# x loaded and the output stored in two halves of 1,024 columns a channel, each half of a buffer refilled by itself

### Which function is being tuned?

```python
mask = (jnp.arange(L) < length[:, None])          # B x L
u_m = x * mask[:, None, :]                        # B x H x L
K = 2 * real(sum_n Cs[h, n] * exp(dtA[h, n] * l)) # H x L
y = irfft(rfft(u_m, 2 * L) * rfft(K, 2 * L))[..., :L] + u_m * D[:, None]
out = x + y * mask[:, None, :]
```

### Which lines change?

Each 1 MB transfer of x and of the output becomes two of 512 KB. Every half has a semaphore of its own for loads. In step k SyncE now waits for both stores of channel k-1, loads only the second half of channel k+3, stores the first half of channel k as soon as its fourth chunk is written, waits for that store to land, and loads the first half of channel k+4 into its place, all ahead of the wait for the kernel table. The second half of the output is stored where the whole was before. TensorE asks for the first half ahead of groups 0 and 1, and for the second ahead of group 2.

```diff
--- before.py
+++ after.py
@@ -45,6 +45,7 @@
 PAR_ALL = 4
 TABLE_SLOTS = ((0,), (1,), (2,), (3, 4))
 LAST_STORES = 3
+HALVES = (slice(0, 1024), slice(1024, 2048))
 PAD_WRITES = 32
 Y_CREDIT = 4
 
@@ -175,7 +176,7 @@
         y_out = sem("y_out")
         k_written = sem("k_written")
         written = sem("written")
-        x_loaded = [sem(f"x_loaded{r}") for r in range(UNROLL)]
+        x_loaded = [[sem(f"x_loaded{r}{half}") for half in "ab"] for r in range(UNROLL)]
         t_loaded = [sem(f"t_loaded{r}") for r in range(UNROLL)]
 
 
@@ -304,7 +305,9 @@
             eng.dma_start(d_in[:, :], D.rearrange("(o h) -> o h", o=1)).then_inc(params_in, 16)
             eng.dma_start(len_i[:, :], lengths.rearrange("(b o) -> b o", o=1)).then_inc(len_in, 16)
             for h in range(UNROLL - 1):
-                eng.dma_start(x_sb[h][:, :], x[:, h, :]).then_inc(x_loaded[h], 16)
+                for half in range(2):
+                    eng.dma_start(x_sb[h][:, HALVES[half]], x[:, h, HALVES[half]]).then_inc(x_loaded[h][half], 16)
+            eng.dma_start(x_sb[UNROLL - 1][:, HALVES[0]], x[:, UNROLL - 1, HALVES[0]]).then_inc(x_loaded[UNROLL - 1][0], 16)
             eng.wait_ge(consts_ready, 1)
             for copy in range(2):
                 eng.dma_start(k_pad[:, copy, :, 0:P], zero[0:UNROLL, :, :]).then_inc(written, 16)
@@ -331,6 +334,10 @@
             def channel_of(tensor, h):
                 return tensor[:, bass.ds(h, 1), :].rearrange("b o l -> b (o l)")
 
+            def half_of(tensor, h, half):
+                halves = tensor.rearrange("b h (s l) -> b (h s) l", s=2)
+                return halves[:, bass.ds(h * 2 + half, 1), :].rearrange("b o l -> b (o l)")
+
             for h in range(2):
                 store_k(h, PROLOGUE_GROUPS.index((True, h)))
                 load_toeplitz(h, h)
@@ -338,15 +345,21 @@
             def step(k, u, q):
                 r = (u + 3) % UNROLL
                 if exists(k, 3) and not first(k):
-                    eng.wait_ge(written, k * 16 + PAD_WRITES)
-                    eng.dma_start(x_sb[r][:, :], channel_of(x, k + 3)).then_inc(x_loaded[r], 16)
+                    eng.wait_ge(written, k * 32 + PAD_WRITES)
+                    eng.dma_start(x_sb[r][:, HALVES[1]], channel_of(x, k + 3)[:, HALVES[1]]).then_inc(x_loaded[r][1], 16)
+                if not first(k):
+                    eng.wait_ge(y_out, k * 8 + (4 + Y_CREDIT))
+                    eng.dma_start(half_of(out, k, 0), x_sb[u][:, HALVES[0]]).then_inc(written, 16)
+                if exists(k, 4) and not first(k):
+                    eng.wait_ge(written, k * 32 + (16 + PAD_WRITES))
+                    eng.dma_start(x_sb[u][:, HALVES[0]], channel_of(x, k + 4)[:, HALVES[0]]).then_inc(x_loaded[u][0], 16)
                 if exists(k, 3):
                     store_k(r, group_no(k, 4))
                 if not first(k):
                     for d in range(4) if final(k) else (3,):
 
                         eng.wait_ge(y_out, y_no(k, d, True) + (Y_CREDIT + 1))
-                        cols = slice(CH * (4 + d) if final(k) and d > 0 else 0, CH * (5 + d))
+                        cols = slice(CH * (4 + d), CH * (5 + d)) if final(k) else HALVES[1]
                         eng.dma_start(channel_of(out, k)[:, cols], x_sb[u][:, cols]).then_inc(written, 16)
                 if exists(k, 3):
                     if not first(k):
@@ -354,7 +367,7 @@
                     load_toeplitz(k + 3, r)
 
             each_step(eng, step)
-            eng.wait_ge(written, (H + LAST_STORES) * 16 + PAD_WRITES)
+            eng.wait_ge(written, (2 * H + LAST_STORES) * 16 + PAD_WRITES)
 
 
         @block.gpsimd
@@ -841,7 +854,8 @@
                                [QL[:, r, i, 1:1 + n] for i in range(2)], False)
 
             eng.wait_ge(act_params, 1)
-            eng.wait_ge(x_loaded[0], 16)
+            for half in range(2):
+                eng.wait_ge(x_loaded[0][half], 16)
             for t, (is_matrices, i) in enumerate(PROLOGUE_GROUPS):
                 if is_matrices:
                     if i == 0:
@@ -885,8 +899,8 @@
 
                 def input_groups(d):
                     if exists(k, 2):
-                        if d == 0:
-                            eng.wait_ge(x_loaded[(u + 2) % UNROLL], 16 if first(k) else (quad + (u >= 2)) * 16 + 16)
+                        if d < 2:
+                            eng.wait_ge(x_loaded[(u + 2) % UNROLL][d], 16 if first(k) else (quad + (u >= 2)) * 16 + 16)
                         for g in INPUT_GROUPS[d]:
                             input_group(g, (u + 2) % UNROLL, group_no(k, g), group_no(pk, g) % 2)
```

### What does the profiler show before the change?

How to read it: one execution, slowest core, us unless ns; L and a number is a source line. 1 busy time by engine, 2 the same in 40 slices (tenths; PEclk the granted TensorE clock), 3 DMA queues, 4 the chain that set the end, 5 groups by cost and what they waited for, 6 DMA issues and landing times.

```text
span 1828.5 us, 44315 instructions
## 1 busy us (share of the span) xinstructions
PE 1719.5 (94%) x12164; PEld 1691.2 (92%) x12164; DVE 1291.0 (71%) x3538; ACT 977.4 (53%) x2965; POOL 747.2 (41%) x1538
## 2 busy tenths in 40 slices
PE   2999999999999999999999999999999999999998
PEld 1999999999999999999999999999999999999998
DVE  6677776777766777767777767777667767677774
ACT  2555555555555555555555555555555555555553
POOL 5434433444344344344344434433434443443430
PEclk9999999999999999999999999999999999999999
DMA  2354554545455545545545454554554555455553
GB/s 79 118 173 158 180 169 168 179 157 179 158 178 172 165 171 169 175 161 177 171 166 178 160 178 174 164 179 163 173 176 163 176 166 173 161 177 170 167 178 127
DMA packets 72103, 302.83 MB, mean 166 GB/s; under 512 B 5513, under 2 KB 39322, under 8 KB 39450
## 3 DMA queue, kind: packets, MB, share of 16 engines
q1 hardware_dynamic: 72090, 302.67, 50.0%
HBM read 167.90 MB, written 134.75 MB: 166 GB/s over the span
## 4 chain that ended last, share of the span: by engine, by line
DMA 47%; PE 39%; DVE 7%; issue 4%; ACT 2%; SPq 2%; DVEq 0%; POOL 0%; ACTq 0%; POOLq 0%
DMA x<-in_x 31%; PE ps_y L793 29%; DMA out<-x 16%; PE ps_split L819 7%; PE ps_state L864 3%; DVE x L755 2%; DVE toeplitz_proj_k L685 1%; SPq L316 1%; ACT toeplitz_proj_k L487 1%; DVE red L570 1%; ACT state L521 1%; PE ps_split L811 0%; DVE lam_s L679 0%; DVE lam_f L677 0%; SPq L342 0%
## 5 line engine op out<-in xcount | busy, mean ns | idle before, releaser
L793 PE MATMUL ps_y<-readout_decay,state 128*128 128x384 f32 (+1 forms) x2688 | 659.2, 353 | 3.0 <-DVE state L748 2.9
L292 POOL TENSOR_TENSOR readout_decay<-fold,lam_s 128x128 fp32r<-128x128 f32 x254 | 98.2, 409 | 947.4 <-PE ps_y L793 947.4
L521 ACT ACTIVATE state<-ps_state 128x128 fp32r<-128x128 f32 x896 | 247.7, 276 | 384.7 <-PE ps_state L864 375.3
L755 DVE COPY_PREDICATED x<-mask,ps_y 128x256 f32<-128x256 uint8 x1024 | 450.2, 440 | 0.4 <-issue 0.4
L793 PEld LDWEIGHTS ps_y<-readout_decay,state 128*128 128x128 f32 x2688 | 423.4, 191 | 4.0 <-DVE state L748 4.0
L748 DVE TENSOR_TENSOR state<-ps_state,state 128x128 fp32r<-128x128 f32 x896 | 260.3, 291 | 223.9 <-ACT state L521 222.7
L515 ACT ACTIVATE state_t<-ps_y 128x128 f32<-128x128 f32 x896 | 248.4, 277 | 240.0 <-PE ps_y L793 240.0
L819 PE MATMUL ps_split<-ident,x 128*128 128x128 f32 x2048 | 293.9, 276 | 71.6 <-DMA x<-in_x 67.2
L819 PEld LDWEIGHTS ps_split<-ident,x 128*128 128x128 f32 x2048 | 241.8, 142 | 95.7 <-issue 80.0
L864 PE MATMUL ps_state<-ident,state_t 128*128 128x128 f32 x896 | 247.0, 276 | 1.5 <-ACT state_t L515 1.5
L793 PE MATMUL ps_y<-toeplitz_proj_k,u0hi 128*128 128x256 f32 (+2 forms) x1024 | 235.9, 313 | 5.6 <-issue 5.6
(11 more groups left out here) (144 smaller groups left out, 2610.5 us busy)
## 6 DMA issues: line engine op xcount, KB each, us to landing
x<-in_x SPq DMA_DIRECT2D x128, 1024.0 KB, 9.4
out<-x SPq DMA_DIRECT2D x127, 1024.0 KB
toeplitz_proj_k<-k_pad SPq DMA_DIRECT2D x256, 128.0 KB
k_pad<-toeplitz_proj_k SPq DMA_DIRECT2D x128, 4.0 KB
out<-x SPq DMA_DIRECT2D x1, 640.0 KB
out<-x SPq DMA_DIRECT2D x3, 128.0 KB
c_in<-in_L_cond_C SPq DMA_DIRECT2D x1, 64.0 KB
e_in<-in_L_cond_log_A_real SPq DMA_DIRECT2D x1, 32.0 KB
```

Of the source, the lines that this page charges most:

```text
L292: eng.tensor_tensor(QL[:, r, i, NQ:NQ + P].rearrange("p (a m) -> p a m", a=2), m, v[:, i, :, :], ALU.mult).then_inc(gen_ready, 1)
L521: eng.activation(S[:, pn % 4, 0, :], ps_state[pn % 2][:, 0:P], ACT.Copy).then_inc(s_hi, 1)
L755: eng.copy_predicated(x_sb[channel_place][:, cols], mask[:, cols], ps_y[number % 4][:, 0:CH]).then_inc(y_out, 1)
L793: ins = eng.matmul(dst, lhs[i == 2], rhs[i == 1], start=first and i == 0, stop=i == 2, skip_group_check=True)
```

### How long did it take before?

| what | before |
|---|---|
| time, median of 3 runs | 1827.32 us (1826.22 to 1827.46) |
| span of the profiled execution | 1828.5 us |
| TensorE (PE) busy | 1719.5 us, 94% |
| VectorE (DVE) busy | 1291.0 us, 71% |
| ScalarE (ACT) busy | 977.4 us, 53% |
| GpSimd (POOL) busy | 747.2 us, 41% |
| granted TensorE clock | 1.000 |
| DMA moved | 302.83 MB, mean 166 GB/s |
| chain that ended last | DMA 47%, PE 39%, DVE 7%, issue 4% |

### What was expected?

The prediction took TensorE to bound the loop, idle mainly in 67.2 us of waits for x. Removing them gave 1827.3 - 67.2 = 1760 us; 2 us allowed for waits on the state made 1762 us, between 1756 and 1774 us.

### What happened to the run time?

Slower: a run takes 10.0% more time than it did.

The changed kernel takes 2008.89 us (median; 2008.75 to 2012.93), against 1826.93 us for the kernel before in the same rounds: 1.100 times as long, 95% interval 1.0987 to 1.1018. The forecast was 1762 us and faster.

The account below looks back on a forecast made before the run.

Parts of the forecast that it names:

- the x wait would vanish: In TensorE's loop: its 64 waits for the load of x, 67.2 us together, would go.
- Both halves should then be in place, and the 67.2 us vanish ... so it becomes the only limit: In the loop: x is loaded in time, TensorE's work alone limits the kernel, 1827.3 - 67.2 = 1760 us.
- 13.6 us: Length of one channel's step in the loop before the change, taken as 1740 us over 128.
- the price of a half: For 512 KB transfers: store then load estimated at 5 to 9 us in place of 13.8 us.
- the second half's path from store to load: Second half of a channel's place: store, then load into it, estimated at 5 to 9 us.
- SyncE's order at 14.5 us a channel: SyncE's queue: 3.4 + 7.6 + 3.4 us would pace the loop at some 1,900 us; slower had chance 0.04.
- four fifths of 4.31: In the SyncE case: a half costs four fifths of a whole transfer, so each store takes 3.4 us.

### Why was the prediction wrong?

**The main cause.** The change makes the engine that issues all transfers, SyncE, wait for one more store to land in every channel, the first half of the output, before it may go on to the kernel table, the next store and the Toeplitz load. That wait averages 7.8 us a channel (966.7 us over 124), and it turns SyncE's queue into a chain of 15.27 us a channel (127 x 15.27 us are 1939 of the 2007 us). In the loop of the kernel before, one channel took 13.9 us (124 output stores from 70.6 to 1778.5 us), against 15.4 us by the same count after, and SyncE had time to spare. The new wait is as long as that because the store lands behind a Toeplitz load that only 2 of the 16 transfer engines carry. With the wait and the early refill (the load of the first half of channel k+4 in step k) taken away and every transfer still in halves, the kernel took 1775.1 us. With the wait and the refill in place and only the Toeplitz load spread over the engines, it took 1741.1 us.

**Right: the x wait would vanish.** The prediction took the 67.2 us in which TensorE waited for x as the loss to be won back, and they went, down to 0.5 us. But a step that takes 1.5 us longer also leaves more time for the load, so this does not show that the refill did it. Halves without the early refill brought most of the gain: TensorE waited 14.9 us for x, and the kernel took 1775.1 us against 1826.6.

**Wrong: "Both halves should then be in place, and the 67.2 us vanish ... so it becomes the only limit".** This step counted the path of the data and left out the path of the engine that issues it. SyncE had 7.6 us a step to spare (969.9 us over 127 waits for the table). The new wait of 7.8 us took all of that, and the longer queue's other issues and waits came on top. The sum needed a second line: all waits of SyncE in series in a step, against the step. That step was also read as too short: 13.6 us is a stretch of 1740 us divided by 128, but that stretch does not hold all 128 steps, and the stores are 13.9 us apart.

**Wrong: the price of a half.** The prediction estimated the second half's path from store to load at 5 to 9 us because each moves half the bytes. By the landings in the trace it was 12.3 us: 4.6 us for the store and 7.7 us for the load (medians). It dismissed the slower side, SyncE's order at 14.5 us a channel, with a chance of 4 in 100. That side was the mechanism, and that its pace came near (15.27 us) is luck, as its parts were wrong. It counts a load of 7.6 us for which SyncE never waits, and it prices each store at 3.4 us, four fifths of 4.31. A store of a half did land in 3.35 us (median of 59) where the last load ahead of it had been issued 5 to 8 us before, in the kernel that reloads the first half late, behind a wait that nothing needs. In the changed kernel the second-half store took 4.6 us, with the refill issued 1.3 us ahead of it, and the first-half store 8.2 us (medians). At 3.4 us the new wait should have fitted into the 7.6 us to spare: with the Toeplitz load spread it took 5.6 us, and SyncE still had 1.45 us a step to spare. What a store costs in this queue is set by what stands ahead of it as well as by its bytes.

**Where the 8.2 us come from.** In the changed kernel the first-half store is issued 0.6 us after the second-half load and some 3 us after the Toeplitz load. The bulk moved at 332 GB/s, and then for 3 us only 0.13 of the transfer engines' time was busy, at 53 GB/s, until the store had landed. The Trainium skill, page "DMA: Bandwidth & Descriptors", section "Queues, rings and completion order", says that each transfer engine takes its descriptors in ring order; the tail in the trace agrees. The same page, section "Why a DMA increments its semaphore by 16 and not by 1", says that the slowest dimension of the two access patterns sets the number of engines. The Toeplitz source had two runs of 64 rows, and the runs agree: written as one run of 128 rows, each of the 256 loads added 14 small packets, the first-half store landed in 6.0 us (median), and the changed kernel took 1741.1 us. In the kernel before, the same line brought a 1 MB load of x from 9.4 to 6.0 us and the time from 1827 to 1741 us. The output of these two kernels is not the reference's, since the matrix then holds other values. The 6.0 us that are left, against 3.35 us, lie behind the second-half load and the Toeplitz load that stand ahead in the queue; this is argued from the order of issue, not tested.

**The rows that should have told.** Two could be read beforehand: SyncE's own waits, with 7.6 us to spare in a step, and a load of x that took 9.4 us although a store of the same 1 MB took 4.3. So something other than its bytes held that load up, and there was no ground to expect that half the bytes would take half the time.

### What carries over to other kernels?

When one engine issues all transfers in order, a wait put into its queue is paid by everything behind it: in two kernels that differ by one such wait it cost 363 us (2223.1 against 1860.4), mostly because a load of x stood behind it. Add up the issuing engine's waits for one step and compare them with the step before looking at the path of the data. Here a small load on two engines held up every large transfer behind it; look for stretches in which the DMA share is low but not zero. The shape of an untouched 128 KB load was worth 85 us, and the halves, next to it, nothing (1741.1 us with them, 1741.5 without).

### What had not been expected of the hardware

The two Toeplitz loads of 128 KB that each channel needs have a quarter of the bytes of the load of x, and held it up by 3.4 us: spread, they took its time to landing from 9.4 to 6.0 us.

The granted clock also fell in the changed kernel (mean 0.973) once TensorE had gaps. In these windows of it TensorE was busy for 1.39 of 4 us, and then ran 4 us at 0.50, the lower level of 1.2 GHz, before it came back to 2.4 GHz (stretch, us, busy us of PE, PEld, DVE, ACT, POOL, clock, DMA share, GB/s):

```profile
188.00:192.00 4.00, 1.39 (x9) 1.08 (x8) 1.74 (x4) 1.25 (x3) 3.53 (x7) 0.87 0.71 240
192.00:196.00 4.00, 4.00 (x16) 4.00 (x16) 0.72 (x3) 0.72 (x3) 0.00 (x0) 0.50 0.25 53
...
200.00:204.00 4.00, 4.00 (x33) 3.96 (x32) 2.93 (x9) 2.07 (x7) 0.00 (x0) 1.00 0.51 140
```

TensorE's busy time rose by 65 us with it (1784.5 against 1719.5). It does not set the pace of that kernel: from 966 to 981 us the clock was 1.00 throughout, and the step still took 15.16 us. Where the wait was kept and x came late the clock fell further, to a mean of 0.904.
